# Nine resident tables padded to 1024 rows, loaded on 128 partitions

## The chip, the core and the metric

The kernel runs on one NeuronCore of a Trainium2 chip. Its engines run side by side and meet only at semaphores: TensorE (PE; its weight loads are shown as PEld), VectorE (DVE), ScalarE (ACT), GpSimd (POOL) and SyncE (SP, which here only issues DMAs). Sixteen DMA engines move all data between DRAM and the on-chip memory, whoever issues the transfer. The metric is device time in microseconds (us) of one execution; the median of several runs counts.

## What is computed

A recommendation tower on 512 samples. 26 embedding tables with 128 columns (1,000 to 125,000 rows) are looked up by `ids`; with the dense vector that makes 27 features a sample. All pairwise dot products of the features, with the dense vector twice, go through three dense layers:

```python
e = jnp.stack([tbl_0[ids[:, 0]], ..., tbl_25[ids[:, 25]]], axis=1)
combined = jnp.concatenate([dense_features[:, None, :], e], axis=1)
interactions = jnp.einsum('bfd,bgd->bfg', combined, combined)
z = jnp.concatenate([dense_features, interactions[:, iu, ju]], axis=1)   # upper triangle
h = jnp.concatenate([z, r_dense_features], axis=1)
h = jnp.maximum(h @ W_top1 + b_top1, 0.0)
h = jnp.maximum(h @ W_top2 + b_top2, 0.0)
y = h @ W_top3
```

## The kernel before

The 512 samples are four tiles of 128. Tables reach the features in two ways.

**Gathered tables.** For 17 tables (18 in tile 0) POOL issues an indirect DMA for each table and tile (line 371): 69 gathers of 128 rows, 64 KB each, one after the other, tile by tile. PE turns them in units of up to four (stage "rows", line 442, five units a tile), ACT copies the turned unit into `feat` (line 579). A unit waits until all its gathers have landed.

**Whole ("hot") tables.** Nine tables of 1,000 rows are loaded whole and looked up by matrix product. Row 8p + c of a table lies on partition p in chunk c, so 1,000 rows take 125 partitions (`SMALL_PARTS`, line 67) by 8 chunks. For each table SP issues two DMAs: the row of 512 indices, broadcast to all those partitions (`ids_row`, line 332), and the table (`table_raw`, line 342; table 0 in two halves, lines 337 and 339). Three slots hold loads, so SP waits before table k until table k-3 has been used (lines 328 to 330). Then, for each table:

- ACT rounds the table to a high part (`table_high`, line 526), builds the one-hot of chunk 7 (lines 536 and 542), and copies the product of two tables earlier to `feat` (line 559). Its high part of table i+2 comes after the last product of table i.
- DVE forms the low part (`table_low`, line 627, raw minus high) and the one-hots of chunks 0 to 6 (line 644).
- PE multiplies the high and the low part of each chunk by its one-hot (line 413): 16 products a table. A table's first product waits for its low part and for the copy of the product two tables earlier, which shares its bank.

**Order.** PE, ACT and DVE walk the same list of stages, written by hand (`plan`, lines 93 to 113). The nine "hot" stages stand first, with the rows units of tile 0 and the first four of tile 1 between them. Behind them stand the "gram" stages (line 455, the dot products, four a tile), "square" and "pairs" (taking the upper triangles), and the layers (lines 484 to 509), with the other rows units spread among them. The last rows unit of tile 3, `("rows", 3, 4)`, holds one table; behind it stand pairs 2, the four gram stages of tile 3 and what follows from them. PE cannot go past a rows unit whose gathers are late.

SP's queue is in order too: the indices of all tiles first, then the loads of tables 0 to 8 (the dense vector, line 344, behind table 3), then the weights (lines 345 to 351).

Of the kernel before, what the change touches and what calls it, by code (L numbers as in the profile page):

```python
# [38 lines left out]
P = 128  # L39
B, D = 512, 128  # L40
TABLES = 26
# [22 lines left out]


SMALL_ROWS, SMALL_CHUNKS = 1000, 8
SMALL_PARTS = SMALL_ROWS // SMALL_CHUNKS
HOT = 9

HALF = 1  # L70
# [53 lines left out]
def placed_features(hot, gathered):  # L124

    picked = sorted(range(HOT), key=place_of)
    return [0] + [1 + i for i in gathered] + [1 + hot[k] for k in picked]


def split_tables(rows_of):  # L130

    hot = [i for i in range(TABLES) if rows_of[i] == SMALL_ROWS][:HOT]
    return hot, [i for i in range(TABLES) if i not in hot]
# [8 lines left out]
def first_tile(k):  # L142

    return HALF_FROM if k >= HOT - HALF else 0


def build_tower(nc, dense_by_d, ids, ids_t, tables, w1, b1, w2, b2, w3, out):
    hot, gathered = split_tables([a.shape[0] for a in tables])

    gathered_for = [gathered + [i for k, i in enumerate(hot) if t < first_tile(k)] for t in range(TILES)]  # L150
    units = [[own[n:n + ROWS_UNIT] for n in range(0, len(own), ROWS_UNIT)] for own in gathered_for]
# [7 lines left out]
    with ExitStack() as ctx:  # L159
# [100 lines left out]
        def onehot_of(k, c):  # L260
            if c < DVE_CHUNKS:
                slot = (DVE_CHUNKS * k + c) % DVE_ONEHOTS
            else:
                slot = DVE_ONEHOTS + k % ACT_ONEHOTS
            return onehot[0:SMALL_PARTS, slot, P * first_tile(k):B]

        def ids_of(k):

            return ids_row[0:SMALL_PARTS, k % SLOTS, P * first_tile(k):B]

        def distance_of(k):
            return distance[0:SMALL_PARTS, P * first_tile(k):B]

# [5 lines left out]
        def high_of(k):  # L279
            return table_high[0:SMALL_PARTS, k % 2, :]  # L280

        def low_of(k):
            return table_low[0:SMALL_PARTS, k % 2, :]

# [37 lines left out]
        def _(sp):  # L322

            sp.dma_start(index[:, :, :], ids.rearrange("(t p) f -> p t f", p=P)).then_inc(ids_in, 16)
            for k, i in enumerate(hot):
                if k >= SLOTS:
# [4 lines left out]
                samples = slice(P * first_tile(k), B)  # L331
                sp.dma_start(ids_of(k), ids_t[i:i + 1, samples].broadcast_to((SMALL_PARTS, B - samples.start)))\  # L332
                  .then_inc(ids_row_in[k % SLOTS], 16)
# [405 lines left out]
```

## Time and profile before

| | us |
|---|---|
| median of three runs | 142.97 (142.03 to 146.03) |
| span of the profiled execution, first to last instruction | 141.0 |
| PE busy | 112.9 (80%) |
| POOL busy | 72.9 (52%) |
| DVE busy | 63.3 (45%) |
| ACT busy | 59.8 (42%) |

The profiled execution is shown by its span alone; the median of the timed runs lies 1.97 us above it. A busy share is an average over two stages: until about 80 us the whole tables are looked up, after that PE computes without a pause. What limits the first stage is read from that stage alone.

### The profile page before, as it was taken

Reading aid. Unit: us, or ns where it says so; the run is one execution under the profiler, and the core shown is the slowest. Engines: PE = TensorE matmul, PEld = TensorE weight load, DVE = VectorE, ACT = ScalarE, POOL = GpSimd, SP = SyncE. Lnnn points to the kernel's source line nnn. Section 1 sums busy time; section 2 is a strip of 40 time slices with the busy share of each in tenths; the row PEclk is TensorE's granted clock in tenths of the full one; section 3 lists DMA queues with packets and bytes.
Section 4 is the critical chain, followed back from the end, with each engine's and each line's share of the span. In section 5 each row is a group of like instructions: output and inputs, shape, how many; then the busy total and the mean of one; then the engine's idle time right before and its main releaser. Section 6 shows DMA issues by size and latency. Waiting matters only on the chain.

```text
span 141.0 us, 1931 instructions
## 1 busy us (share of the span) xinstructions
PE 112.9 (80%) x707; PEld 99.1 (70%) x707; DVE 63.3 (45%) x135; ACT 59.8 (42%) x107; POOL 72.9 (52%) x77
## 2 busy tenths in 40 slices
PE   5627909965496819783596999999999999999994
PEld 5523607753484617571475999999999998999992
DVE  6182244292809174641907224851364462248112
ACT  3015060535637080904909553555434535333220
POOL 3787777777878778787887777772000000000000
PEclk9995685699779975899658999999999999999999
DMA  2654465444444445869854422121000000000000
GB/s 45 99 165 151 163 186 163 163 151 160 153 159 163 155 155 153 222 181 218 195 155 126 107 60 53 47 54 37 0 0 5 0 0 0 0 5 0 0 0 5
DMA packets 6958, 13.59 MB, mean 96 GB/s; under 512 B 2222, under 2 KB 2859, under 8 KB 6949
## 3 DMA queue, kind: packets, MB, share of 16 engines
q1 hardware_dynamic: 4740, 8.94, 20.1%
q0 software_dynamic: 2208, 4.53, 13.1%
q8 instruction: 6, 0.10, 0.3%
q14 instruction: 4, 0.02, 0.0%
HBM read 13.46 MB, written 0.00 MB: 95 GB/s over the span
## 4 chain that ended last, share of the span: by engine, by line
PE 47%; DMA 39%; DVE 5%; SPq 5%; ACT 2%; issue 1%; ACTq 0%
DMA table_raw<-table 39%; PE gram_ps L455 21%; PE gram_ps L413 5%; DVE onehot L644 5%; PE act_ps L486 4%; SPq L332 3%; PE feat_ps L442 3%; PE dve_ps L486 3%; PE act_ps L497 3%; PE dve_ps L497 3%; PE act_ps L484 1%; PE feat_ps L462 1%; PE gram_ps L486 1%; PE dve_ps L484 1%; PE gram_ps L509 1%
## 5 line engine op out<-in xcount | busy, mean ns | idle before, releaser
L371 POOL DMA_INDIRECT rows<-table,index x69 | 72.0, 1044 | 22.2 <-issue 20.7
L413 PE MATMUL gram_ps<-onehot,table_high 125*128 125x512 f32 (+1 forms) x72 | 35.0, 503 | 19.5 <-ACT feat L559 11.3
L413 PEld LDWEIGHTS gram_ps<-onehot,table_high 125*128 125x128 f32 x72 | 17.8, 249 | 26.4 <-ACT feat L559 12.9
L413 PE MATMUL gram_ps<-onehot,table_low 125*128 125x512 f32 (+1 forms) x72 | 33.2, 481 | 0.0
L455 PE MATMUL gram_ps<-feat 128*128 128x108 f32 x256 | 30.1, 275 | 0.1
L455 PEld LDWEIGHTS gram_ps<-feat 128*128 128x128 f32 x256 | 29.3, 192 | 0.6 <-issue 0.3
L644 DVE TENSOR_SCALAR onehot<-ids_row,row_of 125x512 fp32r<-125x512 int32 (+1 forms) x63 | 25.5, 472 | 4.4 <-DMA ids_row<-ids_by_table 4.2
L627 DVE TENSOR_TENSOR table_low<-table_raw,table_high 125x1024 fp32r<-125x1024 f32 x8 | 9.8, 1225 | 32.6 <-issue 28.2
L526 ACT ACTIVATE table_high<-table_raw 125x1024 fp32r<-125x1024 f32 x8 | 8.5, 1057 | 34.3 <-PE gram_ps L413 23.8
L649 DVE COPY blocks<-gram_ps 32x216 f32<-32x216 f32 x32 | 11.9, 373 | 20.1 <-PE gram_ps L455 19.6
L413 PEld LDWEIGHTS gram_ps<-onehot,table_low 125*128 125x128 f32 x72 | 18.1, 251 | 3.9
L586 ACT ACTIVATE blocks<-gram_ps 32x216 f32<-32x216 f32 x32 | 11.0, 343 | 18.1 <-PE gram_ps L455 17.7
L579 ACT ACTIVATE feat<-feat_ps 128x512 f32<-128x512 f32 (+2 forms) x20 | 13.0, 677 | 4.2 <-PE feat_ps L442 4.0
L442 PE MATMUL feat_ps<-ident,rows 128*128 128x128 f32 x69 | 10.7, 279 | 4.7 <-ACT feat L579 4.7
L442 PEld LDWEIGHTS feat_ps<-ident,rows 128*128 128x128 f32 x69 | 8.3, 144 | 6.0 <-ACT feat L579 5.4
L559 ACT ACTIVATE feat<-gram_ps 128x512 f32<-128x512 f32 (+1 forms) x9 | 9.1, 1031 | 1.6 <-PE gram_ps L413 1.6
L486 PE MATMUL act_ps<-pairs_t,w_pairs 117*128 117x128 f32 x48 | 6.7, 275 | 0.0
L536 ACT ACTIVATE distance<-ids_row,minus_row 125x512 f32<-125x512 int32 (+1 forms) x9 | 6.3, 696 | 0.0
L486 PEld LDWEIGHTS act_ps<-pairs_t,w_pairs 117*128 117x128 f32 x48 | 6.0, 191 | 0.0
L542 ACT ACTIVATE onehot<-distance 125x512 fp32r<-125x512 f32 (+1 forms) x9 | 5.6, 619 | 0.3
L393 PE MATMUL feat_ps<-ident 128*128 128x128 f32 x18 | 4.2, 430 | 1.7 <-POOL ident L365 1.7
L393 PEld LDWEIGHTS feat_ps<-ident 128*128 128x128 f32 x18 | 3.9, 330 | 1.7 <-POOL ident L365 1.7
(45 smaller groups left out, 74.8 us busy)
## 6 DMA issues: line engine op xcount, KB each, us to landing
table_raw<-table SPq DMA_DIRECT2D x8, 500.0 KB
ids_row<-ids_by_table SPq DMA_DIRECT2D x8, 250.0 KB
rows<-table,index POOLq DMA_INDIRECT x69, 4.1
w_pairs<-w_top_by_pair SPq DMA_DIRECT2D x1, 702.0 KB
w_dense<-w_top_by_pair SPq DMA_DIRECT2D x1, 512.0 KB
w_sb<-w_top SPq DMA_DIRECT2D x1, 512.0 KB
table_raw<-table SPq DMA_DIRECT2D x2, 250.0 KB
dense_t<-dense_by_d SPq DMA_DIRECT2D x1, 256.0 KB, 17.5
```

The costliest lines, as they stand in the source:

```text
L371: pool.indirect_dma_start(out=rows[:, t, gathered_for[t].index(i), :], out_offset=None, in_=tables[i], in_offset=bass.IndirectOffsetOnAxis ...
L413: return pe.matmul(bank, part[:, D * c:D * (c + 1)], onehot_of(i, c), start=(c == 0 and part is high), stop=(c == SMALL_CHUNKS - 1 and par ...
L442: last = pe.transpose(bank[:, P * n:P * (n + 1)], rows[:, t, gathered_for[t].index(table), :], ident[:, :])
L455: last = pe.matmul(gram_ps[v % 2][:, at:at + GROUP], own.rearrange("p j f -> p (j f)"), own[:, :, 0:F], start=True, stop=True)
L486: last = pe.matmul(own, w1_pairs[0:PAIR_ROWS, m, cols], pairs_t[0:PAIR_ROWS, t % 2, m, :], start=False, stop=(m == PAIR_CHUNKS - 1))
L526: act.activation(high_of(k), table_raw[0:SMALL_PARTS, k % SLOTS, :], ACT.Copy).then_inc(high_ready, 1)
L559: act.activation(feature_slot(1 + len(gathered) + place_of(i), first_tile(i)), samples_of(gram_ps[i % 2], first_tile(i)), ACT.Copy).then_i ...
L579: act.activation(dst, src, ACT.Copy).then_inc(feat_copied, 1)
L586: act.activation(block_slot(t, q, j), gram_block(t, q, j), ACT.Copy).then_inc(gram_by_act, 1)
L627: dve.tensor_tensor(low_of(i), table_raw[0:SMALL_PARTS, i % SLOTS, :], high_of(i).bitcast(F32), ALU.subtract).then_inc(low_ready, 1)
L644: dve.tensor_scalar(onehot_of(i, c), ids_of(i), row_of[0:SMALL_PARTS, c:c + 1], None, ALU.is_equal).then_inc(onehot_by_dve, 1)
L649: dve.tensor_copy(block_slot(t, q, j), gram_block(t, q, j)).then_inc(gram_by_dve, 1)
```

## The change

The nine whole tables are padded with 24 zero rows to 1,024 before they are given to the kernel, and `SMALL_PARTS` becomes 128. All tiles, loads and instructions that ran on 125 partitions run on 128. The number of instructions, their order and their waits stay. The list of table sizes is taken from the inputs, since the padded shapes would no longer tell the whole tables.

```diff
 SMALL_ROWS, SMALL_CHUNKS = 1000, 8
-SMALL_PARTS = SMALL_ROWS // SMALL_CHUNKS
+SMALL_PARTS = P
...
-def build_tower(nc, dense_by_d, ids, ids_t, tables, w1, b1, w2, b2, w3, out):
-    hot, gathered = split_tables([a.shape[0] for a in tables])
+def build_tower(nc, dense_by_d, ids, ids_t, tables, rows_of, w1, b1, w2, b2, w3, out):
+    hot, gathered = split_tables(rows_of)
...
-    tables = [given(f"table_{i}", inputs[f"tbl_{i}"]) for i in range(TABLES)]
-    feature_at = placed_features(*split_tables([a.shape[0] for a in tables]))
+    rows_of = [inputs[f"tbl_{i}"].shape[0] for i in range(TABLES)]
+    to_whole_chunks = ((0, SMALL_PARTS * SMALL_CHUNKS - SMALL_ROWS), (0, 0))
+    tables = [given(f"table_{i}", np.pad(inputs[f"tbl_{i}"], to_whole_chunks) if i in split_tables(rows_of)[0]
+                    else inputs[f"tbl_{i}"]) for i in range(TABLES)]
+    feature_at = placed_features(*split_tables(rows_of))
```

## Rows read from the trace of the kernel before

**Rows 1.** The page: 40 slices of the span, busy tenths, granted clock.

```profile
PE   5627909965496819783596999999999999999994
PEclk9995685699779975899658999999999999999999
```

**Rows 2.** Chain of waits, by line; then its last DMA piece (start, length).

```profile
DMA table_raw<-table 39%; PE gram_ps L455 21%; PE gram_ps L413 5%; DVE onehot L644 5%; PE act_ps L486 4%; SPq L332 3%; PE feat_ps L442 3%; PE dve_ps L486 3%; PE act_ps L497 3%; PE dve_ps L497 3%; PE act_ps L484 1%; PE feat_ps L462 1%; PE gram_ps L486 1%; PE dve_ps L484 1%; PE gram_ps L509 1%
...
54.70 13.95 DMA table_raw<-table
```

**Rows 3.** ACT in order of time: start, length, line; first, sixth, last high part.

```profile
18.47 1.06 ACT L526 ACTIVATE table_high<-table_raw 125x1024 fp32r<-125x1024 f32 x1 [5.05 <-DMA table_raw<-table]
...
56.42 1.06 ACT L526 ACTIVATE table_high<-table_raw 125x1024 fp32r<-125x1024 f32 x1 [3.95 <-PE gram_ps L413]
...
58.66 1.05 ACT L559 ACTIVATE feat<-gram_ps 128x512 f32<-128x512 f32 x1
59.50 0.77 ACT L579 ACTIVATE feat<-feat_ps 128x512 f32<-128x512 f32 x1
...
73.89 1.06 ACT L526 ACTIVATE table_high<-table_raw 125x1024 fp32r<-125x1024 f32 x1 [3.44 <-PE gram_ps L413]
```

**Rows 4.** Line 413, one table a stretch: PE busy, PEld, PEclk, DMA, GB/s.

```profile
60.70:64.60 3.90, 3.86 (x16) 2.93 (x16) 1.00 0.74 193
68.60:75.40 6.80, 6.71 (x16) 5.04 (x16) 0.54 0.56 155
```

**Rows 5.** DVE in order of time: first one-hots, then tables 5 and 7.

```profile
6.62 2.86 DVE L644 TENSOR_SCALAR onehot<-ids_row,row_of 125x512 fp32r<-125x512 int32 x7 [3.08 <-DMA ids_row<-ids_by_table]
...
50.33 1.22 DVE L627 TENSOR_TENSOR table_low<-table_raw,table_high 125x1024 fp32r<-125x1024 f32 x1 [4.10 <-issue]
51.48 2.85 DVE L644 TENSOR_SCALAR onehot<-ids_row,row_of 125x512 fp32r<-125x512 int32 x7
...
66.51 1.23 DVE L627 TENSOR_TENSOR table_low<-table_raw,table_high 125x1024 fp32r<-125x1024 f32 x1 [4.95 <-issue]
```

**Rows 6.** Hardware queue: packets, MB, engine share; 3-6.5, 34-36, 20-22, 57-59 us.

```profile
q1 hardware_dynamic: 141, 0.28, 32.0%
...
q1 hardware_dynamic: 94, 0.22, 28.6%
...
q1 hardware_dynamic: 152, 0.36, 68.8%
...
q1 hardware_dynamic: 198, 0.44, 85.1%
```

**Rows 7.** Line 371 alone: issue to landing, 20 to 57 us, 78 to 96 us.

```profile
DMA to landing us min/median/max: 3.7/4.2/6.3
...
DMA to landing us min/median/max: 2.5/2.5/3.6
```

**Rows 8.** PE in order of time: warm-up at the start, last rows units.

```profile
1.72 4.21 PE L393 MATMUL feat_ps<-ident 128*128 128x128 f32 x18 [1.72 <-POOL ident L365]
...
117.87 0.71 PE L442 MATMUL feat_ps<-ident,rows 128*128 128x128 f32 x5
```

**Rows 9.** All engines by stretch: PE, PEld, DVE, ACT, POOL busy, PEclk, DMA, GB/s.

```profile
80.00:118.50 38.50, 38.40 (x342) 37.56 (x340) 17.31 (x41) 18.90 (x44) 12.23 (x13) 1.00 0.11 25
119.70:141.00 21.30, 19.42 (x173) 18.83 (x171) 7.50 (x19) 5.71 (x16) 0.00 (x0) 1.00 0.01 2
```

**Rows 10.** POOL in order of time: gathers, two of 69 and the last.

```profile
66.59 2.06 POOL L371 DMA_INDIRECT rows<-table,index  x1 [0.30 <-issue]
68.95 1.28 POOL L371 DMA_INDIRECT rows<-table,index  x1 [0.30 <-issue]
...
94.95 0.94 POOL L371 DMA_INDIRECT rows<-table,index  x1 [0.30 <-issue]
```

**Rows 11.** The page's costliest groups: gathers; busy, mean ns, idle before.

```profile
L371 POOL DMA_INDIRECT rows<-table,index x69 | 72.0, 1044 | 22.2 <-issue 20.7
```

**Rows 12.** ACT in order of time: copies of the last two rows units.

```profile
118.50 0.97 ACT L579 ACTIVATE feat<-feat_ps 128x512 f32<-128x512 f32 x2 [0.96 <-PE feat_ps L442]
```

More of the change, by code:

```diff
@@ L735 @@
     out = nc.dram_tensor("y", (B, 1), F32, kind="ExternalOutput").ap()
-    build_tower(nc, dense_by_d, ids, ids_t, tables, w1, b1, w2, b2, w3, out)
+    build_tower(nc, dense_by_d, ids, ids_t, tables, rows_of, w1, b1, w2, b2, w3, out)
     result = run_bass_kernel_spmd(nc, [arrays], core_ids=[0])
```

## The prediction

> **What bounds the kernel now.** I read the 40 slices first. PE has gaps up to about 80 us and none behind it, and its granted clock changes between levels only in that first part [rows 1]. So there are two stages, and only the first has time to give. Next the chain of waits by line: its largest entry, 39%, is the load of the whole tables [rows 2]. ACT's list in order of time shows the rhythm. The high part of table 1 starts at 18.47 us and that of table 8 at 73.89, seven steps apart: 7.92 us a table [rows 3]. The view names PE as what ended ACT's idle time there. That can't be the bound, since PE needs 3.9 us for the 16 products of a table at 2.4 GHz and 6.7 at 1.2 [rows 4], DVE 1.15 + 2.85 = 4.0 [rows 5], and ACT, with a copy of a rows unit, from 56.42 to 60.27 = 3.85 [rows 3]. Only the DMA is left, as the chain says: its piece for the last table begins at 54.70, and the high part that waits for the table starts at 73.89 [rows 2, 3].
>
> Why are the loads slow? Where the hardware queue carries only loads on 125 partitions, its packets take 32.0% and 28.6% of 16 engines, which is about five engines of 16 (31.25%). Where the dense vector or the weights on 128 partitions join, it takes 68.8% and 85.1% [rows 6]. In megabytes: 0.22 in 2 us against 0.44 in 2 us. So the loads on 125 partitions leave eleven engines idle.
>
> **The change, part by part.**
>
> *Loads.* If the share goes from 5 to all 16 engines, a table's 7.92 us of transfer become 7.92 x 5/16 = 2.5 us. The nearest rows give a less good end: the rate only doubles (0.22 to 0.44 MB in 2 us), so 4.0 us. The other end is no gain, 7.9. I take 2.5 to 4.0, because the rows with 128 partitions are of this queue and this issuer; both values lie at or below the 4.0 us that DVE needs, so the difference isn't visible. Latency: a load is issued when the table three before it is used up. With at most 4.0 us of transfer, 2.5 from issue to landing as for a gather beside little traffic [rows 7], 1.06 high part, 1.2 low part and 2.85 one-hots [rows 3, 5], a loop of three tables takes 11.6 us, 3.9 a table.
>
> *Padding.* 24 of 1,024 rows more to move: 2.4% of 2.5 us, nothing. PE, DVE and ACT work on 128 lanes instead of 125 side by side; no row shows one operation at both counts, so from nothing to 2.4% of a step of 4 us, 0.1 us a table, hidden below.
>
> *First stage.* The start moves little. The first one-hots begin at 6.62, behind the index load [rows 5], and PE's warm-up ends at 5.93 [rows 8]; I let the one-hots begin at about 4.2. DVE then makes seven one-hots (2.9), the low part of table 0 in halves (1.4), and table 1's share (4.0): 12.5. PE ends table 1 at about 15. Behind it a table costs 3.9 on PE plus a rows unit of four turns, 0.71 x 4/5 = 0.57 [rows 8], so 4.4; seven tables: 46. Waits for gathers within the stage may add 2. So PE leaves the first stage at about 48, not 80.
>
> *Second stage.* From 80.0 to 118.5 PE is busy 38.4 of 38.5 us [rows 9]. Moved to 48 that ends at 86.5, and the whole at 48 + 61 = 109. But this work contains rows units, and POOL's gathers don't move: the last one starts at 94.95 [rows 10] and lands 2.5 later [rows 7], 97.5. **POOL's gathers become the bound.** PE will reach each rows unit of tiles 2 and 3 too early.
>
> *Do the gathers keep their pace?* Alone one takes 0.94 and 0.30 to the next; the 69 took 72.0 us on POOL [rows 11], 72.0 - 69 x 0.945 = 6.8 more than free ones. The lengthened ones lie beside DVE's work: the gather that starts at 66.59, while the subtraction of lines 66.51 to 67.74 runs, takes 2.06, and 66.59 + 2.06 - 0.94 = 67.71; the next, under one-hots, takes 1.28 [rows 5, 10]. So a gather that starts during a subtraction stands until its end, and one under one-hots is 0.34 longer. [...] DVE does the same work after, only closer. With a start every 1.3 us a subtraction of 1.23 holds one up by 1.23² / 2.6 = 0.58 on average: 8 x 0.58 + two halves of 0.2 = 5.0, and 9 x 0.34 = 3.0 for the one-hots: 8.0, so 1.2 later than now. Bounds: no start falls into a subtraction (3.0, so 3.8 earlier), or each is hit at its beginning and two gathers per table run under one-hots (11.2 + 6.1 = 17.3, so 10.5 later).
>
> *The end.* Last gather landed 97.5 + 1.2 = 98.7. Its one turn and ACT's copy take 0.14 and, from 0.97 for two copies [rows 12], under 0.5; with hand-overs 0.8. The gram stage of tile 3 starts at 99.5 instead of 119.7, and behind it stand 21.3 us [rows 9]: span 120.8. PE has its earlier work done by then: it needs 86.5 plus its waits, and the waits are for the same gathers. With the 1.97 us that the median lies above the span: **122.8 us**.
>
> The weights are issued behind table 8, so they come some 30 us earlier and nobody waits for them.
>
> **Rivals.**
>
> *PE stays slow in the first stage.* At 1.2 GHz a table takes 6.7 instead of 3.9 [rows 4]. If all eight from table 1 on do, the stage ends near 12 (table 1's start) + 8 x 7.3 = 70, the whole at 70 + 61 + 2 = 133. It decides from an end of the stage at 120.8 - 61 = 60, that is from about four slow tables of eight. For it: all low stretches of the clock lie in this stage [rows 1], and small waits for gathers remain. Against: the long waits go away. Table 6 ran at full clock until 64.6, PE then stood 4 us, and table 7 began at the low level [rows 4]. Chance 0.17, 124 to 133.
>
> *PE slows behind a wait for gathers late.* Waiting for the last units, PE could begin the last 21.3 us at 1.2 GHz; a stretch like table 7's costs 6.7 - 3.9 = 2.8 us, so about 125.6. No row has a wait of 2 to 3 us and the clock behind it. Chance 0.08.
>
> *Gathers are held up more than on average*, up to the bound: 126 to 132. Chance 0.08.
>
> *The number of engines doesn't follow the partitions.* Then the loads stay at five engines, 2.4% longer: 7.92 x 9 x 0.024 = 1.7, so 144.7. [...] Chance 0.05.
>
> *Slower than before.* PE, fed by gathers in small batches, falls to 1.2 GHz behind the first stage and stays there. Its work behind 48 us is 38.5 + 21.3 = 59.8 at 2.4 GHz; by 6.7/3.9 = 1.72 it would be 103, so the span 151 and the time 153. It is slower than now only from 93 us, that is if some three quarters run slow. Against it: from 80 us on PE is granted full clock throughout [rows 9], and the waits are short. Chance 0.03.
>
> **How the numbers follow.** Gather bound, 119 to 126: 0.59, and that is the predicted time. The rivals above take 0.17, 0.08, 0.08, 0.05 and 0.03 (0.41 together). The range of 118.5 to 131 takes in the first, the late slowing, most of the held-up gathers and three quarters of the slow first stage: 0.59 + 0.08 + 0.06 + 0.12 = 0.85; below it lies only the case that no gather meets a subtraction. 2% (2.9 us) is about what a measurement of this kernel can tell from no change. Faster by more: all but the last two cases, 0.92. Within 2%: 0.05. Slower: 0.03.
>
> **What would show it.** Right: the hardware queue's share far above 32% in bursts while tables load, high parts about 4.4 us apart, PE done with the whole tables near 48 us, PE then idle in front of rows units (line 442) with POOL or the gather's landing as releaser, POOL busy back to back until about 96 us, and the chain of waits led by the gathers. Wrong: high parts still 6 us apart or more (DMA or clock), a PE without gaps behind the first stage (PE bound), or POOL done much later than 97 us.

## The result and the profile after

| | before | after |
|---|---|---|
| median, us | 142.94 (142.03 to 146.03, 4 runs) | 126.19 (124.66 to 126.9, 4 runs) |
| span of the profiled execution, us | 141.0 | 125.1 |
| PE busy, us | 112.9 | 104.9 |
| POOL at line 371, us | 72.0 | 75.7 |

The ratio is 0.8817, with the interval 0.8737 to 0.8898. Measured again, in the run that stands below as *again*, it was 0.8748 (0.8666 to 0.8831). Some executions of one and the same kernel take 1.5 to 6% longer than its fastest; the ratios leave these out, the medians and the ranges contain them. The profiled execution of after is the slowest of its four: 126.9 us in all, 0.7 above the median.

The page of after: the span, and three lines of the 40 slices (busy tenths; PEclk is the granted clock in tenths).

```profile
span 125.1 us, 1931 instructions
...
PE   4868925999991039999999999899999389999993
...
POOL 2889898778888777788787878787878600000000
PEclk9999996799999555999999999999999976999999
```

Behind the start PE has three gaps left: near 18 us (digits 2, 5), from 38 to 46 (1, 0, 3) and near 98 (3). In or behind each the granted clock is below full speed for two or three slices. POOL works without a pause until about 99 us.

The chain of waits by line (compare [rows 2]) and the costliest group of instructions (compare [rows 11]; busy us, mean ns, idle us before):

```profile
POOL rows L371 59%; PE gram_ps L455 7%; PE act_ps L486 2%; DMA rows<-table,index 2%; DMA index<-ids 2%; PE act_ps L497 1%; PE dve_ps L497 1%; PE dve_ps L486 1%; PE gram_ps L486 1%; PE feat_ps L462 1%; POOLq L159 1%; PE gram_ps L509 1%; PE act_ps L484 1%; PE dve_ps L509 0%; PE gram_ps L484 0%
...
L371 POOL DMA_INDIRECT rows<-table,index x69 | 75.7, 1096 | 22.1 <-issue 20.7
```

The loads of the whole tables, 39% of the chain before, are gone from it; the gathers hold 59%.

The hardware queue's packets, MB and share of 16 engines from 3 to 6.5 and from 34 to 42 us, which answer to [rows 6]:

```profile
q1 hardware_dynamic: 466, 0.89, 91.7%
...
q1 hardware_dynamic: 745, 1.83, 63.9%
```

Where only loads of tables and indices stood at the start, about five engines (32.0%) have become nearly all sixteen (91.7%), and 0.28 MB in 3.5 us have become 0.89.

ACT in order of time (start, length, idle before), which answers to [rows 3]: the high part of table 1, and those of tables 4 to 8.

```profile
9.61 1.07 ACT L526 ACTIVATE table_high<-table_raw 128x1024 fp32r<-128x1024 f32 x1 [0.20 <-DMA table_raw<-table]
...
26.07 1.06 ACT L526 ACTIVATE table_high<-table_raw 128x1024 fp32r<-128x1024 f32 x1 [4.03 <-PE gram_ps L413]
...
30.18 1.06 ACT L526 ACTIVATE table_high<-table_raw 128x1024 fp32r<-128x1024 f32 x1 [0.19 <-PE gram_ps L413]
...
33.81 1.06 ACT L526 ACTIVATE table_high<-table_raw 128x1024 fp32r<-128x1024 f32 x1 [0.28 <-PE gram_ps L413]
...
37.93 1.06 ACT L526 ACTIVATE table_high<-table_raw 128x1024 fp32r<-128x1024 f32 x1 [0.20 <-PE gram_ps L413]
...
52.46 1.06 ACT L526 ACTIVATE table_high<-table_raw 128x1024 fp32r<-128x1024 f32 x1 [3.82 <-PE gram_ps L413]
```

Three steps of 3.95 us on average (26.07 to 37.93), with ACT idle only 0.2 to 0.3 us: there a table costs what PE and DVE need for it. The last step is 14.5 us, and over the seven steps from table 1 to table 8, which gave 7.92 us before, a table takes 6.12 (9.61 to 52.46). What stood there is in PE's list: the rows units that waited for gathers, and the end of the kernel.

```profile
20.15 1.11 PE L442 MATMUL feat_ps<-ident,rows 128*128 128x128 f32 x4 [3.70 <-DMA rows<-table,index]
...
45.82 1.09 PE L442 MATMUL feat_ps<-ident,rows 128*128 128x128 f32 x4 [7.79 <-DMA rows<-table,index]
...
59.05 1.03 PE L442 MATMUL feat_ps<-ident,rows 128*128 128x128 f32 x8
...
99.86 0.63 PE L442 MATMUL feat_ps<-ident,rows 128*128 128x128 f32 x4 [2.10 <-DMA rows<-table,index]
...
101.06 0.30 PE L442 MATMUL feat_ps<-ident,rows 128*128 128x128 f32 x1 [0.56 <-DMA rows<-table,index]
101.81 0.99 PE L462 MATMUL feat_ps<-ident,pairs 128*117 128x128 f32 x3
...
102.59 8.54 PE L455 MATMUL gram_ps<-feat 128*128 128x108 f32 x64
```

PE stands 3.70 and 7.79 us in the first stage, which ends at 59.05, and 2.10 and 0.56 us before the last two rows units. The one table of the last unit is what everything waits for. Its gather starts at 98.49, and its transfer is the last DMA piece of the chain (start, length):

```profile
98.49 2.43 DMA rows<-table,index
```

### The profile page after: what moved, and what is told of

Same layout as the page of the kernel before. It is cut to its first block, busy times and chain, and to the rows that moved or that the text cites. A ratio compares the mean times of both kernels' runs of the same rounds, so it can differ in the third digit from the quotient of the medians.

```text
span 125.1 us, 1931 instructions
## 1 busy us (share of the span) xinstructions
PE 104.9 (84%) x707; PEld 94.9 (76%) x707; DVE 63.5 (51%) x135; ACT 60.6 (48%) x107; POOL 76.5 (61%) x77
## 4 chain that ended last, share of the span: by engine, by line
POOL 59%; PE 18%; issue 17%; DMA 4%; POOLq 1%; DVE 0%
POOL rows L371 59%; PE gram_ps L455 7%; PE act_ps L486 2%; DMA rows<-table,index 2%; DMA index<-ids 2%; PE act_ps L497 1%; PE dve_ps L497 1%; PE dve_ps L486 1%; PE gram_ps L486 1%; PE feat_ps L462 1%; POOLq L159 1%; PE gram_ps L509 1%; PE act_ps L484 1%; PE dve_ps L509 0%; PE gram_ps L484 0%
## 5 line engine op out<-in xcount | busy, mean ns | idle before, releaser
L371 POOL DMA_INDIRECT rows<-table,index x69 | 75.7, 1096 | 22.1 <-issue 20.7
L644 DVE TENSOR_SCALAR onehot<-ids_row,row_of 128x512 fp32r<-128x512 int32 (+1 forms) x63 | 26.6, 481 | 13.8 <-PE gram_ps L413 11.3
L413 PE MATMUL gram_ps<-onehot,table_high 128*128 128x512 f32 (+1 forms) x72 | 29.5, 423 | 1.9 <-ACT table_high L519 1.6
L413 PE MATMUL gram_ps<-onehot,table_low 128*128 128x512 f32 (+1 forms) x72 | 28.1, 406 | 0.0
L442 PE MATMUL feat_ps<-ident,rows 128*128 128x128 f32 x69 | 11.7, 292 | 14.6 <-DMA rows<-table,index 14.6
L413 PEld LDWEIGHTS gram_ps<-onehot,table_high 128*128 128x128 f32 x72 | 14.7, 205 | 5.8 <-ACT table_high L519 1.8
L413 PEld LDWEIGHTS gram_ps<-onehot,table_low 128*128 128x128 f32 x72 | 14.7, 204 | 2.7
L526 ACT ACTIVATE table_high<-table_raw 128x1024 fp32r<-128x1024 f32 x8 | 8.5, 1062 | 10.1 <-PE gram_ps L413 8.5
L627 DVE TENSOR_TENSOR table_low<-table_raw,table_high 128x1024 fp32r<-128x1024 f32 x8 | 9.8, 1222 | 3.4 <-ACT table_high L526 3.3
L536 ACT ACTIVATE distance<-ids_row,minus_row 128x512 f32<-128x512 int32 (+1 forms) x9 | 6.2, 694 | 0.0
L542 ACT ACTIVATE onehot<-distance 128x512 fp32r<-128x512 f32 (+1 forms) x9 | 5.6, 620 | 0.3
```

Of the source, the lines that this page charges most:

```text
L371: pool.indirect_dma_start(out=rows[:, t, gathered_for[t].index(i), :], out_offset=None, in_=tables[i], in_offset=bass.IndirectOffsetOnAxis ...
L413: return pe.matmul(bank, part[:, D * c:D * (c + 1)], onehot_of(i, c), start=(c == 0 and part is high), stop=(c == SMALL_CHUNKS - 1 and par ...
L442: last = pe.transpose(bank[:, P * n:P * (n + 1)], rows[:, t, gathered_for[t].index(table), :], ident[:, :])
L526: act.activation(high_of(k), table_raw[0:SMALL_PARTS, k % SLOTS, :], ACT.Copy).then_inc(high_ready, 1)
L627: dve.tensor_tensor(low_of(i), table_raw[0:SMALL_PARTS, i % SLOTS, :], high_of(i).bitcast(F32), ALU.subtract).then_inc(low_ready, 1)
L644: dve.tensor_scalar(onehot_of(i, c), ids_of(i), row_of[0:SMALL_PARTS, c:c + 1], None, ALU.is_equal).then_inc(onehot_by_dve, 1)
```

## Experiments: what the change is

The theory: the time comes from the number of DMA engines that a transfer uses, and what is left is set by the gathers. The rivals: that 128 lanes of compute matter, that the indices or the tables alone do, that transfer size does, or that PE or the clock sets the end.

**One half of the change.** *tables128* pads and loads only the tables on 128 partitions; indices and all work stay on 125. The cut is against the changed kernel; the two half loads of table 0 are altered in the same way.

```diff
-SMALL_PARTS = P
+SMALL_PARTS = SMALL_ROWS // SMALL_CHUNKS
...
-                    sp.dma_start(table_raw[0:SMALL_PARTS, k % SLOTS, :], table)...
+                    sp.dma_start(table_raw[:, k % SLOTS, :], table)...
...
-    to_whole_chunks = ((0, SMALL_PARTS * SMALL_CHUNKS - SMALL_ROWS), (0, 0))
+    to_whole_chunks = ((0, P * SMALL_CHUNKS - SMALL_ROWS), (0, 0))
```

> Only the tables are padded and loaded on 128 partitions; the index rows stay on 125 and all engines compute on 125 lanes. [...] That is PE's own pace, so the time is near that of the changed kernel, 126 to 128 us, and high parts start about 4.4 us apart. Rival 1 (all partitions of both loads must be 128, or the 125-lane compute matters): 135 us or more. Rival 2 (the gain came from the padding of the index rows): near 143.

*ids128* is the kernel before and broadcasts only the indices to 128 partitions.

```diff
-                sp.dma_start(ids_of(k), ids_t[i:i + 1, samples].broadcast_to((SMALL_PARTS, ...)))
+                sp.dma_start(ids_row[:, k % SLOTS, P * first_tile(k):B], ids_t[i:i + 1, samples].broadcast_to((P, ...)))
```

> Only the index rows are loaded on 128 partitions; the tables are not padded and are loaded on 125. [...] Rival 1 (the tables' load alone decides): 141 to 143. Rival 2 (either part alone brings the whole gain): 126.

Measured, beside 143.68 for before: 126.62 us with the tables alone, 131.04 with the indices alone, where 128 to 131 were expected: tables done at about 65 us, with high parts 6 us apart, and 61 us of work behind them. (These two and the next two versions were run once each; the differences that are read from them are 12 us and more.) High parts lie 4.88 us apart in the one (14.15 to 48.33, seven steps; the 4.4 expected was the author's estimate), 6.51 in the other (16.55 to 62.12). The hardware queue from 20 to 36 us, first tables128, then ids128:

```profile
q1 hardware_dynamic: 1016, 2.87, 57.8%
```

```profile
q1 hardware_dynamic: 812, 2.19, 38.7%
```

The tables alone bring the whole gain, as far as one run tells, and the gathers then bind at once (59% of that chain). The indices alone bring 12.6 of 17 us, which fits with tables that then have more of their five engines' time; that isn't shown. The two halves don't add up, because the second bound is near.

**The partitions or the engines.** *split112* stays on 125 partitions without padding, but issues each load as two DMAs, of 112 and of 13 partitions. *parts127* is the change with 127 in place of 128.

```diff
+                def split(dst, src, came):
+                    for own in (slice(0, FIRST_PARTS), slice(FIRST_PARTS, SMALL_PARTS)):   # FIRST_PARTS = 112
+                        sp.dma_start(dst[own], src[own]).then_inc(came, 16)
...
-                act.wait_ge(table_in[k % SLOTS], 16 * (k // SLOTS + 1))
+                act.wait_ge(table_in[k % SLOTS], 32 * (k // SLOTS + 1))
```

> The kernel before, nothing padded, compute on 125 lanes; each load of a table or of an index row is split into one DMA for partitions 0 to 111 and one for 112 to 124. [...] Rival (the transfer has to span all 128 partitions): 138 us or more.

```diff
-SMALL_PARTS = P
+SMALL_PARTS = 127
```

> The changed kernel with 127 partitions instead of 128 (tables padded to 1,016 rows). [...] Rival 1 (the number of partitions matters only roughly, 127 is as good as 128): 126. Rival 2 (partitions are dealt to the engines in groups of eight, whatever their number): 126.

Measured: 125.4 us, where 125 to 128 were expected as for the changed kernel, and 360.86, where 320 to 400 were expected. The hardware queue from 20 to 36 us, split112 first, then parts127, and behind it the gathers' group in parts127:

```profile
q1 hardware_dynamic: 1121, 2.84, 73.7%
```

```profile
q1 hardware_dynamic: 167, 0.34, 5.6%
```

```profile
L371 POOL DMA_INDIRECT rows<-table,index x69 | 66.6, 966 | 22.2 <-issue 20.7 <-DMA index<-ids 1.5
```

125 partitions in two pieces, and so in smaller transfers, are as good as 128 in one, and 127 in one piece are the worst of all: 5.6% is one engine of sixteen (6.25%), and the high parts lie 30.77 us apart. So neither the lanes, nor the padding, nor the number of partitions as such makes the time, but how many engines a load keeps busy: from 3 to 6.5 us loads on 125 partitions in one piece have 32.0% of them, in two pieces 71.8%. parts127 shows a second thing: with the tables 30 us apart, the 69 gathers take 66.6 us on POOL, hardly more than 69 free ones (69 x 0.944 = 65.1). In parts127 DVE's work is spread out, but so is the traffic of the DMA engines. In after the two come apart: from 41 to 47 us the weights take the engines, and DVE has nothing to do from 40.76 to 47.80. The hardware queue from 41 to 47 us, and one of the five gathers that start in this time (0.94 or 0.95 us each):

```profile
q1 hardware_dynamic: 984, 1.41, 94.3%
```

```profile
45.24 0.95 POOL L371 DMA_INDIRECT rows<-table,index  x1 [0.30 <-issue]
```

So it isn't the traffic: what lengthens the gathers on POOL is DVE's work near them.

## Experiments: what sets the time now

**The gathers or PE.** *again* is after, unchanged; the next three stood beside it on the same chip. *fewer_gathers* leaves out the last five gathers: units 3 and 4 of tile 3 use rows of tile 2.

> The changed kernel once more, as the base that the three others are set against: 124.7 to 127 us.

```diff
+                    if t == TILES - 1 and q >= 3:
+                        continue
...
+                    old = t - 1 if t == TILES - 1 and q >= 3 else t
```

> The changed kernel without its last five gathers (tile 3, units 3 and 4; PE turns the rows of tile 2 in their place, so the lookup of these five tables is wrong for tile 3). Theory (the gathers set the end, with PE close behind): in the changed kernel PE stands 2.10 us before unit 3 and 0.56 before unit 4, and then runs into 3.4 us at 1.2 GHz; without the gathers it goes on at 97.7 us at full clock, so 2.7 + about 1.5 = 3 to 4.5 us less, 121.5 to 123. Rival 1 (PE is the bound already): no difference. Rival 2 (the gathers bound with a wide margin): 8 us less or more.

Measured: again 127.02 us (125.39 to 129.94), fewer_gathers 124.1 (121.15 to 124.65). In PE's list of fewer_gathers the late wait is gone, and the gram stage of tile 3 runs at full clock (granted 1.00 from 101.25 to 108.41 us):

```profile
99.40 0.71 PE L445 MATMUL feat_ps<-ident,rows 128*128 128x128 f32 x5
...
101.25 7.33 PE L458 MATMUL gram_ps<-feat 128*128 128x108 f32 x64
```

So the last gathers are what PE waits for. All runs of fewer_gathers lie below all runs of again, and the medians are 2.9 us apart; with ranges as wide as these that isn't to be told from the 3 to 4.5 us that were expected. Five gathers are 6.2 us of POOL's time (5 x 1.245), and not all of it comes back: PE reaches these units at 99.40 without a wait, where in again it had waited 2.00 + 0.68 us, so its own work would have let it in only 2.7 us earlier.

**What lengthens the gathers.** *one_input_low* leaves the subtraction out: the low part is the raw table times zero, an instruction with one input instead of two. The count of DVE's instructions stays, but not their length: the new one takes 0.69 us where the subtraction took 1.23.

```diff
-                        dve.tensor_tensor(low_of(i), table_raw[...], high_of(i).bitcast(F32), ALU.subtract)
+                        dve.tensor_scalar(low_of(i), table_raw[...], 0.0, None, ALU.mult)
```

> The changed kernel, the low part of each table made by an instruction with one input from the on-chip memory (raw times 0) instead of two (raw minus high): the low products are left out of the sum in effect, all waits and product counts stay. Theory (a gather that starts while DVE runs the two-input subtraction stands until its end, 75.7 us of POOL work against 65 for 69 free gathers): POOL's work falls to 68 to 71 us, the last gather starts at 92 to 95 us instead of 98.5, and the time falls by 2.5 to 5 us, to 121 to 123.5, where PE becomes the bound. Rival (gathers are longer beside any DVE work, whatever its inputs): POOL's work stays at 74 or more and the time within 1 us.

Measured: 122.85 us (121.89 to 123.91), ratio 0.8527 (0.8453 to 0.8601). The gathers' row (durations min, median, max in ns, first and last start):

```profile
L371 POOL DMA_INDIRECT rows<-table,index x69: 940/945/1673, 3.0 to 94.0; - x69
```

They take 71.2 us instead of the 77.2 of again, and the longest is 1.67 us; the last one starts at 94.0 instead of 100.06. The spans of the two profiled executions differ by the same 6.0 (128.1 and 122.1), the medians by 4.2. The time and the last start are as expected. But PE did not become the bound: it still waited 1.60 and 0.61 us before the last two units.

**The weights behind table 8.** The wait of 7.79 us at 45.82 comes while 1,726 KB of weights, issued from 36.24 on, go through the same DMA engines as the gathers (the hardware queue has 94.3% of them from 41 to 47 us); from 30 to 40 us a gather took 2.9 to 8.8 us from issue to landing, median 6.2. *weights_later* lets SP wait for the gathers of unit 0 of tile 1 before it issues the weights.

```diff
+            sp.wait_ge(rows_in[1][0], 16 * len(units[1][0]))
```

> The changed kernel; SP waits for the gathers of tile 1's unit 0 before it issues the weights. Theory (the weights, issued at 36 us, share the 16 engines with these gathers, whose last lands 8 us after its start instead of 2.5, and PE stands 7.8 us for them; but the gathers set the end): that wait shrinks to 3 to 5 us, PE leaves the whole tables at 54 to 56 instead of 59 us, and the time stays within 1.5 us, since the last gather starts when it did. Rival 1 (PE's lateness sets the end): 3 to 4 us less. Rival 2 (the gathers wait for something else): the wait stays at 7 to 8 us.

Measured: 128.32 us (127.92 to 129.14), ratio 0.8921 (0.8854 to 0.8987): by the ratio slower than again (2.5 us), where a time within 1.5 us was expected. Two lines of PE, and behind them the last gather of the second one's unit:

```profile
40.70 0.63 PE L443 MATMUL feat_ps<-ident,rows 128*128 128x128 f32 x4 [0.31 <-DMA rows<-table,index]
...
52.79 1.09 PE L443 MATMUL feat_ps<-ident,rows 128*128 128x128 f32 x4 [4.16 <-DMA rows<-table,index]
```

```profile
45.94 0.95 POOL L372 DMA_INDIRECT rows<-table,index  x1 [0.30 <-issue]
```

The named wait shrank to 0.31 us, and another came a unit later, where the last gather starts at 45.94 and PE goes on 6.9 us behind it; the weights are now issued at 40.58. The first stage still ended at 58.70, which the expectation put at 54 to 56. In again, with the weights where the change has them (issued at 38.57), the waits were 3.57 and 4.27 us, and the stage ended at 58.2. So the weights delay the unit whose gathers come with them, but the end of the stage hardly moves. The next run says what sets it.

**The order.** *order9* moves the rows units of tiles 0 and 1 to later places, so that PE doesn't stand before them within the first stage.

```diff
-        ("hot", 0, 0), ("hot", 1, 0), ("rows", 0, 0), ("rows", 0, 1), ("hot", 2, 0), ("rows", 0, 2), ("hot", 3, 0),
...
+        ("hot", 0, 0), ("hot", 1, 0), ("rows", 0, 0), ("hot", 2, 0), ("hot", 3, 0), ("rows", 0, 1), ("hot", 4, 0),
...
+        ("hot", 8, 0), ("rows", 1, 0), ("rows", 1, 1), ("rows", 1, 2),
```

> The changed kernel with only the order of stages altered: rows units stand later among the whole tables, so that PE does not stand for gathers there (3.7 and 7.8 us in the changed kernel). Theory (the gathers set the end; PE's waits in the first stage are paid for by gathers that are late anyway): PE leaves the whole tables at 48 to 52 us instead of 59, stands longer before the last rows units, and the time stays within 1.5 us of the changed kernel, 125 to 128.5. Rival (PE's lateness sets the end): 4 us less or more.

Measured: 129.34 us (128.5 to 132.04), ratio 0.8997 (0.8891 to 0.9102): slower than again, where the same was expected. PE ended the tables early, at 49.61, as expected. The gathers paid for it:

```profile
L370 POOL DMA_INDIRECT rows<-table,index x69: 940/944/3604, 3.2 to 101.5; - x69
```

The longest takes 3.60 us, and the last starts at 101.5, 3.0 later than in after. When PE is early, DVE's tables follow each other without a gap, and the gathers stand longer. *order9_one_input* puts that to the proof: the order of order9 with the one-input low part (so again without the subtraction). It was run on another chip; its ratio to before there counts.

> Both edits at once: the later places of the rows units, and the low part made by an instruction with one input (raw times 0, so the low products are left out of the sum in effect). In the kernel with the later places alone POOL's gathers took 78.5 us, two of them 3.60, and the time was 129.3; with the one-input instruction alone 71.2 us, none over 1.7, and 122.9. Theory (gathers lengthen where DVE's two-input subtraction and its one-hots follow each other without a gap, and the later places make DVE denser): without the subtraction the later places cost nothing, POOL's gathers take 70 to 73 us, none over 2, and the time is 121 to 124. Rival (a dense run of one-hots alone holds the gathers): 75 us or more on POOL, single gathers near 3 us, and 125 to 129.

Measured: 122.91 us (122.45 to 124.35), ratio 0.8609 (0.8534 to 0.8683).

```profile
L370 POOL DMA_INDIRECT rows<-table,index x69: 941/945/1949, 3.2 to 95.5; - x69
```

With the same order of stages, the one-input instruction takes away every gather over 2 us, and of the time 0.039 of before's, 5.6 us. So the long holds come with the subtraction, followed at once by the one-hots, and not with a dense run of one-hots alone. Whether its two inputs or its length do it isn't shown: the instruction in its place has one input and is shorter too. For it as well a gather that starts within it seems to wait for its end. POOL's line, and behind it DVE's:

```profile
21.85 1.53 POOL L370 DMA_INDIRECT rows<-table,index  x1 [0.30 <-issue]
```

```profile
21.78 0.70 DVE L625 TENSOR_SCALAR table_low<-table_raw 128x1024 fp32r<-128x1024 f32 x1 [0.65 <-issue]
```

The instruction ends at 22.48, the gather 0.90 later, nearly a free gather's whole length. Two more gathers that start 0.11 us into one of these instructions (here and in one_input_low) took 1.50 and 1.49 us; under one-hots alone it is 1.28.

**Fewer gathers by more whole tables.** *hot11* and *hot12* load eleven and twelve tables whole (61 and 57 gathers are left), with rows units in later places.

```diff
-HOT = 9
+HOT = 11
```

> Eleven whole tables instead of nine, so 61 gathers instead of 69, with the rows units placed as late as the other order has them. Theory (the gathers set the end at 1.25 us each and PE has some 10 us to spare once it does not stand in the first stage): the last gather starts at 89 to 92 us instead of 98.5, PE leaves the whole tables at 53 to 58 us, and the time is 116 to 121. Rival 1 (two more tables bring more collisions of DVE with the gathers, and PE's extra products cost what the gathers give): 124 or more.

> All twelve tables of 1,000 rows whole, 57 gathers. Theory (balance of PE and gathers): the last gather starts at 85 to 88 us, PE leaves the whole tables at 58 to 62 us and has some 37 us of work behind them, so PE is the bound: gram of tile 3 from 96 to 99 us, time 118 to 122, no better than with eleven. Rival (the gathers still set the end): 112 to 116.

Measured: hot11 123.04 us (121.8 to 128.82), ratio 0.8478 (0.8398 to 0.8557); hot12 125.63 (124.24 to 128.4), ratio 0.8707 (0.8622 to 0.8792). Both missed on the slow side. In hot12 PE is the bound at the end, as expected: it comes to its last rows unit at 104.00, where the last gather starts at 93.86. But it comes late, because it stood for gathers in the first stage, and the gathers that remain became longer: 72.6 us for 61 and 74.6 for 57. hot12 shows how. POOL's list, and behind it DVE's of the same stretch:

```profile
26.95 3.60 POOL L371 DMA_INDIRECT rows<-table,index  x1 [0.31 <-issue]
30.86 3.60 POOL L371 DMA_INDIRECT rows<-table,index  x1 [0.30 <-issue]
34.77 3.60 POOL L371 DMA_INDIRECT rows<-table,index  x1 [0.30 <-issue]
```

```profile
26.44 1.22 DVE L627 TENSOR_TENSOR table_low<-table_raw,table_high 128x1024 fp32r<-128x1024 f32 x1
27.57 2.86 DVE L644 TENSOR_SCALAR onehot<-ids_row,row_of 128x512 fp32r<-128x512 int32 x7
30.34 1.23 DVE L627 TENSOR_TENSOR table_low<-table_raw,table_high 128x1024 fp32r<-128x1024 f32 x1
31.48 2.86 DVE L644 TENSOR_SCALAR onehot<-ids_row,row_of 128x512 fp32r<-128x512 int32 x7
```

A gather that starts at 26.95, within the subtraction of 26.44 to 27.66, ends at 30.55: not with the subtraction, but just behind the seven one-hots, which end at 30.43. By then the next subtraction is running; the next gather starts within it, at 30.86, and so on, five times: one gather for each table, 3.91 us apart instead of 1.245. While DVE had no gap, the two engines stayed in this step.

The last of the five starts at 42.59 and lands 9.4 us later, with the weights (issued at 43.07) on the same engines: the hardware queue has 75.8% of them from 43 to 52 us. PE stood 8.10 us for it, until 52.09, and the first stage of hot12 ended only at 64.4.

hot11 is nevertheless the fastest version here with the whole computation: its interval lies below both of the change's, some 3% under again. Its chain is led by PE:

```profile
PE gram_ps L455 24%; POOL rows L371 22%; PE gram_ps L413 13%; DMA rows<-table,index 5%; PE act_ps L486 4%; PE feat_ps L442 4%; PE dve_ps L486 3%; PE act_ps L497 3%; PE dve_ps L497 3%; DMA index<-ids 2%; PE act_ps L484 2%; PE feat_ps L462 1%
```

Its last gather starts at 93.0, and PE comes to that unit only at 98.59 without a wait for it. So in hot11 PE's work is the bound at the end, and the gathers are some 3 us early.

## Why the prediction was right, and where it was off

**The loads: right.** "Five engines of 16" became sixteen (91.7%), a table's pace fell from 7.92 us to 3.95 where nothing else stands (4.4 with a rows unit was predicted; 6.12 with the waits of the first stage), and the loads left the chain of waits. No row of before shows a load on 128 partitions alone, so the sixteen engines in 7.92 x 5/16 were the author's estimate. From 3 to 6.5 us the loads have 75.5% in tables128, 71.8 in split112 and 6.6 in parts127, beside 32.0 in before, and the times follow. Padding cost nothing that can be seen: a high part takes 1.06 us before and after, and split112, without padding, 125.4 us in all.

**The bound moved to the gathers: right.** The chain holds them with 59%, PE stands before the last rows units, and fewer_gathers takes that wait away.

**PE leaves the first stage at 48: wrong, it was 59.** The step that failed is "waits for gathers within the stage may add 2". They added 3.70 + 7.79 = 11.5 us; table 1 ended at 16.0 instead of 15, and the seven tables behind it took 31.6 us besides the waits, where the sum had 30.8. Both waits are of terms that the prediction had too small:

- The wait of 3.70 us is for held gathers. The last gather of that unit is the eighth; with free ones it would have started at 3.0 + 7 x 1.245 = 11.7, it started at 14.72 and itself stood for 3.30 us (its lines stand below), while PE was there at 16.45.
- The wait of 7.79 us is for a gather that started at 37.68 and let PE go on 8.1 us later. The prediction took 2.5 us for a landing, from the rows beside little traffic; [rows 7] has 4.2 beside loads. And "nobody waits for" the weights is true of the weights, but not of the gathers that went through the engines with them. How the 8.1 us divide isn't shown.

The clock had a share, too. (The 2.4 and 1.2 GHz of the prediction and of one expectation stand for the granted levels that [rows 4] shows as 1.00 and 0.54; no run shows a frequency.) PE's products of table 2, and of tables 6 and 7, behind the two waits, took 1.1 and 1.9 us longer than at full clock (3.90 us for one table, 7.54 for two in a row). Line 413 in these stretches: PE busy, PEld, granted clock, DMA share, GB/s.

```profile
20.92:25.95 5.03, 5.03 (x16) 3.71 (x16) 0.77 0.45 166
46.56:55.97 9.41, 9.41 (x32) 7.27 (x32) 0.79 0.40 101
```

The sum also set the gathers against PE's work at the end of the kernel only, and not at the end of the first stage. There it would have told: the stage's last rows unit, `("rows", 1, 3)`, needs 18 + 16 = 34 gathers. The first starts at 3.0, 33 more at 1.245 us are 41.1, with the 8.0 us of hold-ups that the prediction itself counted 52.1, and 2.5 to land: 54.6 us at the earliest. In after the 34th gather starts at 54.01, and PE came to it behind 59.05 without a wait: there the two earlier waits decided. In weights_later it starts only at 56.37 and lands 2.5 later: wherever the weights stand, that unit could not be turned before 58.9. And order9, whose rows units stand later, ended the tables at 49.61.

It did not cost the predicted time, because the end hangs on the gathers. But it used up the slack: PE should have been 12 us early at the last rows units (86.5 to 98.7), and was 2.7 early (2.10 + 0.56). fewer_gathers shows the same from the other side. So that the time still came out in the range is in part luck: with 2.7 us more of waits in the first stage PE would have set the end.

**The end: three terms mis-sized, 4.3 us in this execution.** The span was predicted at 120.8 and was 125.1.

- Gathers held up: the last start was to move from 94.95 by 1.2 us and moved by 3.54, to 98.49: 2.3 more. The average took a start anywhere in DVE's cycle as equally likely, and a hold only to the end of the subtraction. The trace of after shows the second wrong, and hot12 the first. One gather makes up most of it. POOL's list of after, and behind it DVE's:

```profile
14.72 3.30 POOL L371 DMA_INDIRECT rows<-table,index  x1 [0.30 <-issue]
```

```profile
13.90 1.23 DVE L627 TENSOR_TENSOR table_low<-table_raw,table_high 128x1024 fp32r<-128x1024 f32 x1
15.04 2.87 DVE L644 TENSOR_SCALAR onehot<-ids_row,row_of 128x512 fp32r<-128x512 int32 x7
```

  The subtraction ends at 15.13, the gather at 18.02, behind the one-hots (17.91); by the prediction's rule it would have taken 15.13 - 14.72 + 0.94 = 1.35 us, so 1.95 less. The rows of before had no such case; the one that set the model [rows 5, 10] was a subtraction with a gap ahead of it. The 3.30 here and the first 3.60 of hot12 end 2.89 us behind the subtraction, where a free gather takes 0.94 in all. That it needs the subtraction, one_input_low and order9_one_input show; by which of its properties stays open. The first section's "meet only at semaphores" holds for the program's own waits: here POOL stands for DVE without one. The upper bound of 10.5 us was wide enough: order9, the worst of the versions with 69 gathers, had 101.5, 6.5 beyond before.
- From the last landing (100.92) to the gram stage (102.59) it took 1.67 instead of 0.8: 0.9 more. Not in the sum were layer 3 and pairs 2, which stand between the last rows unit and the gram stage in the order.
- From the gram stage to the end it took 22.5 instead of 21.3 us: 1.2 more. The 64 products took 8.54 us at a mean granted clock of 0.84, where at 1.00 they take 7.33 (fewer_gathers). This is the rival "PE slows behind a wait late", given 0.08: it came in this execution, at less than half of its price of 2.8. In again it cost 2.0 (23.3 us from the gram stage to the end).

2.3 + 0.9 + 1.2 = 4.4, less 0.1 for the landing: 4.3. On the medians the miss is smaller, 126.2 against 122.8, since the profiled execution was the slowest. The measured 126.19 lies on the border between the predicted case (119 to 126) and the rival of gathers held up more (from 126).

**The other rivals.** "PE stays slow in the first stage" did not come about: the clock was low only in or behind the waits of 3.70 and 7.79 us, where it cost 3.0 us; the waits themselves were 11.5. "More held up than on average" did, in part: by 2.3 us. The two that give no gain fell with the 91.7% and with the clock, which was back at full speed within three slices behind each wait.

**Open.** Why a gather that starts within a subtraction mostly goes on when the subtraction ends, as the prediction had it (seven of eight in after, none longer than 2.02 us), and is sometimes held until the one-hots behind it have ended, for 3.30 to 4.00 us (the longest in fewer_gathers). The start within the subtraction doesn't sort the cases. In order9 two gathers start 0.51 us into a subtraction (POOL's lines, then DVE's):

```profile
19.42 3.60 POOL L370 DMA_INDIRECT rows<-table,index  x1 [0.30 <-issue]
23.33 1.62 POOL L370 DMA_INDIRECT rows<-table,index  x1 [0.30 <-issue]
```

```profile
18.91 1.22 DVE L626 TENSOR_TENSOR table_low<-table_raw,table_high 128x1024 fp32r<-128x1024 f32 x1
...
22.82 1.22 DVE L626 TENSOR_TENSOR table_low<-table_raw,table_high 128x1024 fp32r<-128x1024 f32 x1
```

Also open: whether the two inputs of the subtraction or its length bring the long holds; an instruction of one input and 1.23 us would tell. How much of the wait of 7.79 us was due to the weights. Why weights_later is slower than again. And when the clock falls late: behind waits of 2.10 and 0.56 us it fell, in one_input_low behind 1.60 and 0.61 too (granted 0.63 from 95.44 to 98.78), and in order9_one_input behind 2.04 and 0.67 it did not (1.00 from 96.91 to 106.52; its 64 products took 7.29 us).

## What to carry to other kernels

Look at a load's share of the sixteen DMA engines before anything else: here loads on 125 partitions had 32.0% of them and loads on 127 had 5.6%, where loads on 128 had 91.7%, and for 125 either padding (126.19 us) or a second DMA for the last 13 partitions (125.4) mended it; no other count was run by itself. When a bound goes, set the next one against every place where the old one's slack was used, here the 34 gathers before the end of the first stage, not only against the end. And an average over a periodic hold-up is no forecast when the two engines can lock: here the gathers grew longer the denser DVE's subtractions and one-hots followed each other, and moving work off the gathers onto whole tables gave back only a part.

## What the runs showed of the hardware that was not expected

- 127 partitions made the kernel 2.9 times as long as 128 (360.86 to 126.19 us), with one engine's share of work (5.6%); 112 + 13 were as good as 128 (125.4).
- A gather of 0.94 us stood for 3.60 when it met a subtraction with one-hots directly behind it, and kept meeting the next one, five times in a row. With a shorter one-input instruction in the subtraction's place none took more than 1.95.
- A gather's way from issue to landing grew from 2.4 us (median from 78 to 100 us) to as much as 8.8 (30 to 40 us; 2.0 of it on POOL) while tables and weights went through the same engines. On POOL itself such traffic cost a gather nothing: 0.94 and 0.95 us with the hardware queue at 94.3%.
- The clock fell behind waits on the last rows units of 2.10 and 0.56 us in after (granted 0.62 from 102.59 to 106.0), and not behind waits of 2.04 and 0.67 in order9_one_input (1.00).
